# Slot attention between two passes: one table set, products in PSUM, the last tile's values slot tile by slot tile

## The chip, the cores and the metric

The kernel runs on all 8 cores of one Trainium2 chip. Each core executes the same program and writes its own 128 of the 1024 output rows. The metric is the device time of the slowest core in microseconds (us); lower is better. A timed run gives one such number, and a profiled run gives the span of every core and a record of every instruction of one core.

The engines are TensorE (PE, matrix products and transposes, whose results go to PSUM), ScalarE (ACT, functions from a table set that has to be loaded), VectorE (DVE) and GpSimd (POOL), beside the DMA queues. Each takes its instructions in program order and waits at a semaphore until another engine has counted it up.

## The reference, cut to what matters

Four blocks follow each other: slot attention, a mixture of small experts, cross attention, a second mixture. The change touches only the first. There the 1024 rows of x are the slots, and the context has 6404 rows of 128.

```python
x = x + tanh(g_xattn[0]) * L0_xattn(layernorm(x), ctx_1024, ...)
Pn = rmsnorm(P, input_norm_w);  k_proj = Pn @ Wk.T;  v_proj = Pn @ Wv.T
for _ in range(3):
    sn = rmsnorm(slots, slot_norm_w)
    scores = (sn @ Wq.T) @ k_proj.T * SCALE
    attn = softmax(scores, axis=-2)                  # over the slots
    attn = attn / (attn.sum(-1, keepdims=True) + EPS)  # over the context
    slots = gru_cell(attn @ v_proj, slots, ...)
# gru_cell(x, h):
r = sigmoid(xr + hr); z = sigmoid(xz + hz)
n = tanh(xn + r * hn)
return (1.0 - z) * n + z * h
```

The next pass needs the slots of the one before, since every context row is normalised over all slots. Each core therefore computes passes 1 and 2 for all 1024 slots, and only in pass 3 keeps its own 128.

## The kernel before, in words

Everything lies transposed: a slot is a column, its 128 features are the partitions. The 6404 context rows make `UT` = 51 tiles of 128. In a pass, tile j gets six products for its scores (L658 to L660, two halves of 512 slots, each product split in fp16 into high and low parts), a maximum on VectorE (L896), an exponential with its sum on ScalarE (L784), and 24 products for the values, 8 slot tiles times three parts (L668, L672, L679), which add up in PSUM banks 4 to 6 over the whole pass. The column 129 of each accumulator is the sum by which the slot is divided. The passes are written out by hand, one program for each engine, and nothing else sets their order.

Between two passes the work is a chain in small steps, of which each engine's list names its own:

- VectorE divides the sums: three additions and a reciprocal (`den`, L937, L939), then scales the accumulators of slot tiles 0 to 2 and 6, 7 into `n_t` (L943). ScalarE scales tiles 3 to 5 (L822).
- TensorE transposes the 8 tiles (L741), and ScalarE copies them back in two halves (`u_t`, L825).
- The gates are fp32 products with 512 columns (`gate`, L700). Each gate sums a part from the slots and a part from the update in PSUM. The slots' parts of the gates r and z are computed beside the last two tiles (`early_gates`). GH is the slots' part of the candidate; its half 1 (`GH + 1`, bank 7) is computed ahead of the transposes and its half 0 behind them. Then come, for each half, the update's parts GR, GZ, GN.
- ScalarE takes the sigmoids of r (L828), z (L833) and -z (L834), the last being 1 - z. VectorE multiplies r with GH (L946) and adds GN (L950). ScalarE takes the tanh (L816). GpSimd multiplies z with the slots (L881). VectorE multiplies the candidate with 1 - z (L954) and adds the two (L956): these are the new slots.
- `SlotQueries` makes the next pass's queries: ScalarE squares (L177), TensorE averages (L173) and projects (L169), ScalarE takes the logarithm and the exponential of -1/2 of it (`roots`, L183, L186), VectorE scales (L192), ScalarE rounds to fp16 (`highs`, L198) and VectorE takes the rest (`lows`, L203).

`keep_awake` (L61) and the zero products at L694 are fillers: 10 behind the gates and 18 ahead of a pass's first scores. The 18 also clear the accumulators.

## Time and profile before

| | |
|---|---|
| time, median of 3 runs | 866.59 us (862.67 to 867.59) |
| profiled execution, its own time | 866.42 us |
| span of its slowest core | 864.7 us (all cores 858.4 to 864.7) |
| TensorE busy | 817.3 us, 95% |
| VectorE busy | 598.1 us, 69% |
| ScalarE busy | 491.4 us, 57% |
| GpSimd busy | 462.8 us, 54% |
| mean granted TensorE clock, slowest core | 0.994 |

Busy times are sums over the whole span. Between two passes the chain goes from engine to engine, and there the share of an engine says little. A timeline row has the start, the duration of the row (of all its instructions, if several are merged), the instruction and how often, and in brackets the idle time of the engine just before it, with what ended it. A wait shows as that idle time. The end of a product is modelled, and instructions on one engine overlap by some tens of nanoseconds.

### The profile page before, as it was taken

Reading aid. Unit: us, or ns where it says so; the run is one execution under the profiler, and the core shown is the slowest. Engines: PE = TensorE matmul, PEld = TensorE weight load, DVE = VectorE, ACT = ScalarE, POOL = GpSimd, SP = SyncE. Lnnn points to the kernel's source line nnn. Section 1 sums busy time; section 2 is a strip of 40 time slices with the busy share of each in tenths; the row PEclk is TensorE's granted clock in tenths of the full one; section 3 lists DMA queues with packets and bytes.
Section 4 is the critical chain, followed back from the end, with each engine's and each line's share of the span. In section 5 each row is a group of like instructions: output and inputs, shape, how many; then the busy total and the mean of one; then the engine's idle time right before and its main releaser. Section 6 shows DMA issues by size and latency. Waiting matters only on the chain. (4 is left out here: it accounts for less than half of the span.)

```text
span 864.7 us, 16781 instructions; the slowest of 8 cores (858.4 to 864.7 us)
## 1 busy us (share of the span) xinstructions
PE 817.3 (95%) x6145; PEld 490.6 (57%) x6165; DVE 598.1 (69%) x1295; ACT 491.4 (57%) x1012; POOL 462.8 (54%) x579
## 2 busy tenths in 40 slices
PE   3679999999999999999999989999999999999998
PEld 1556767665567667644444657655444444444458
DVE  5859999995799999849998459685566276521123
ACT  4756666666566666668998554434333433444442
POOL 3437777761477777515887006545544544555630
PEclk9899999999999999999999999999999999999999
DMA  8900000000000000000000700000000000000000
GB/s 209 281 20 2 2 1 2 2 3 1 1 2 2 2 1 2 2 1 1 2 2 1 254 39 2 1 1 2 1 1 1 1 0 1 1 1 2 0 1 4
DMA packets 11265, 18.37 MB, mean 21 GB/s; under 512 B 944, under 2 KB 10672, under 8 KB 10800
## 3 DMA queue, kind: packets, MB, share of 16 engines
q1 hardware_dynamic: 11184, 17.32, 6.7%
q8 instruction: 48, 0.79, 0.4%
q14 instruction: 33, 0.27, 0.1%
HBM read 17.25 MB, written 0.07 MB: 20 GB/s over the span
## 5 line engine op out<-in xcount | busy, mean ns | idle before, releaser
L1501 POOL TENSOR_TENSOR x_exps_lo<-x_exps 128x512 f16<-128x512 f32 (+2 forms) x204 | 171.3, 843 | 180.8 <-ACT x_exps L1485 141.3
L1485 ACT ACTIVATE x_exps<-ps 128x512 f32<-128x512 f32 (+2 forms) x255 | 130.1, 512 | 181.1 <-PE ps L1418 180.6
L876 POOL TENSOR_TENSOR slot_exps_lo<-slot_exps 128x832 f16<-128x832 f32 (+1 forms) x102 | 158.0, 1549 | 83.2 <-ACT slot_exps L784 83.2
L896 DVE TENSOR_REDUCE slot_mx<-ps 128x1 f32<-128x1024 f32 x153 | 185.9, 1215 | 14.5 <-PE ps L660 13.9
L784 ACT ACTIVATE slot_exps<-ps,slot_nb 128x1024 f32<-128x1024 f32 x153 | 168.8, 1103 | 11.8 <-DVE slot_nb L899 10.3
L1523 DVE TENSOR_REDUCE run_max<-ps 128x1 f32<-128x512 f32 (+1 forms) x208 | 130.4, 665 | 51.9 <-PE ps L1391 49.7
L790 ACT ACTIVATE slot_vh<-ctx_rows,slot_rec 128x129 f16<-128x129 f32 x153 | 61.3, 401 | 103.6 <-DVE slot_rec L907 103.6
L658 PE MATMUL ps<-slot_qh,ctx_rms_t_hi 128*128 128x512 f16 x306 | 116.2, 380 | 3.7 <-ACT slot_exps L784 3.1
L659 PE MATMUL ps<-slot_ql,ctx_rms_t_hi 128*128 128x512 f16 x306 | 116.0, 379 | 0.0
L660 PE MATMUL ps<-slot_qh,ctx_rms_t_lo 128*128 128x512 f16 x306 | 116.0, 379 | 0.0
L913 DVE TENSOR_TENSOR slot_exps_lo<-slot_exps 128x192 f16<-128x192 f32 (+1 forms) x102 | 97.8, 959 | 0.0
L1514 DVE TENSOR_TENSOR x_exps_lo<-x_exps 128x512 f16<-128x512 f32 (+1 forms) x51 | 33.3, 652 | 83.9 <-PE ps L1430 73.0
L1428 PE MATMUL ps<-x_exps,ctx_ln_rows 128*128 128x512 bf16 (+2 forms) x254 | 86.7, 342 | 1.2
L1418 PE MATMUL ps<-q_shifted_hi,ctx_ln_t 128*128 128x512 f16 (+2 forms) x255 | 85.7, 336 | 0.0
L1430 PE MATMUL ps<-x_exps_lo,ctx_ln_rows 128*128 128x512 f16 (+2 forms) x255 | 85.3, 334 | 0.3 <-POOL x_exps_lo L1501 0.2
L1417 PE MATMUL ps<-q_shifted_lo,ctx_ln_t 128*128 128x512 f16 (+2 forms) x255 | 85.5, 336 | 0.0
L1416 PE MATMUL ps<-q_shifted_hi,ctx_ln_t 128*128 128x512 f16 (+2 forms) x255 | 85.3, 335 | 0.1
L672 PE MATMUL ps<-slot_vl,slot_exps 128*128 128x129 f16 x867 | 75.1, 221 | 6.0 <-POOL slot_vl L869 1.0
L1427 PE MATMUL ps<-x_exps,ctx_ln_rows 128*128 128x512 bf16 (+2 forms) x236 | 80.1, 339 | 0.0
L668 PE MATMUL ps<-slot_vh,slot_exps 128*128 128x129 f16 x867 | 74.4, 221 | 0.1
L679 PE MATMUL ps<-slot_vh,slot_exps_lo 128*128 128x129 f16 x867 | 74.4, 221 | 0.0
L1391 PE MATMUL ps<-ctx_ln_t,q_hi 128*128 128x512 f16 (+1 forms) x208 | 69.3, 372 | 0.9 <-ACT q_hi L1464 0.5
(236 smaller groups left out, 1223.9 us busy)
## 6 DMA issues: line engine op xcount, KB each, us to landing
ffn_w<-in_ffn_w SPq DMA_DIRECT2D x1, 6144.0 KB, 21.7
ffn_w<-in_ffn_w SPq DMA_DIRECT2D x1, 4224.0 KB, 21.0
ctx_rows<-in_ctx SPq DMA_DIRECT2D x1, 1024.0 KB, 11.5
ctx_rows<-in_ctx SPq DMA_DIRECT2D x1, 896.0 KB, 10.3
ctx_rows<-in_ctx SPq DMA_DIRECT2D x1, 768.0 KB, 7.2
slot_w<-in_slot_w SPq DMA_DIRECT2D x1, 576.0 KB, 9.9
x_rows<-in_x SPq DMA_DIRECT2D x1, 512.0 KB, 7.1
ctx_rows<-in_ctx SPq DMA_DIRECT2D x1, 512.0 KB, 8.9
```

The costliest lines, as they stand in the source:

```text
L658: pe.matmul(o, k.pth[:, tile(j)], qh[:, half(h)], start=True, stop=False)
L659: pe.matmul(o, k.pth[:, tile(j)], ql[:, half(h)], start=False, stop=False)
L660: ins = pe.matmul(o, k.ptl[:, tile(j)], qh[:, half(h)], start=False, stop=True)
L784: act.activation(e[:, j % R, :].rearrange("p (h n) -> p h n", h=2), ps[:, b:b + 2, :], ACT.Exp, bias=nb[:, j % R, :], accum_out=sums[:, j ...
L876: pool.tensor_tensor(el[:, q, at], e[:, q, at], top(e[:, q, at]), ALU.subtract).then_inc(el_ready, 1)
L896: m_chain(dve.tensor_reduce(mx[:, q, :], ps[:, b:b + 2, :], AX.XY, ALU.max))
L913: dve.tensor_tensor(el[:, q, at], e[:, q, at], top(e[:, q, at]), ALU.subtract)
L1418: pe.matmul(o, k.n_t[:, j, 1, :], qh[:, b, w], start=False, stop=True).then_inc(s_ready, 1)
L1428: pe.matmul(o, k.n_rows[:, j, 1, :], eh, start=False, stop=False)
L1485: act.activation(e[:, u % R, 0:w], ps[:, u % NSB, 0:w], ACT.Exp).then_inc(exp_done, 1)
L1501: pool.tensor_tensor(el[:, q, 0:w], e[:, q, 0:w], top(e[:, q, 0:w]), ALU.subtract).then_inc(pool_low, 1)
L1523: dve.tensor_reduce(runmax[:, h, g:g + 1], ps[:, bank(use), 0:keys], AX.X, ALU.max).then_inc(side_free, 1)
```

## The change

All edits lie in `slot_attention` and `SlotQueries.roots`. The logarithm and exponential of the next queries come from one table set, and each half does both before the other half starts. The sigmoid of -z is gone; GpSimd computes 1 - z from z ahead of the product z times slots. The tanh goes to the PSUM banks of the gate r, and its product with 1 - z stays there. The first half's last two steps on VectorE are put between those of the second half. The last context tile's values go slot tile by slot tile, and after tiles 2, 5 and 7 a semaphore lets VectorE divide that bank. Both products GH move behind the transposes, and half 0 of it behind GR. The first scores of a pass take the high parts first and the low parts last. The fillers at the head of passes 2 and 3 are 9, and those behind the gates wait for z in place of r.

```diff
@@ -184 +183,0 @@
-        for h in range(2):
@@ -587 +586 @@
-    den_ready = k.sem("sg_den")
+    den_ready, zn_ready, nz_ready, acc_done, gh_ps = (k.sem(f"sg_{n}") for n in ("den", "zn", "nz", "acc", "gh_ps"))
@@ -595 +594 @@
-    AWAKE, AWAKE_GATES, AWAKE_LAST = 18, 10, 5
+    AWAKE, AWAKE_GATES, AWAKE_LAST = 9, 10, 5
@@ -616,0 +616,3 @@
+    def dens_before(it):
+        return 3 * it
@@ -620,0 +623,2 @@
+    LAST_OF_BANK = (2, 5, 7)
@@ -652,0 +657,11 @@
+                    if j == 0 and it:
+                        for h in range(2):
+                            pe.wait_ge(sq.high, 2 * it + h - 1)
+                            o = ps[:, pair(it, j) + h, :]
+                            pe.matmul(o, k.pth[:, tile(j)], qh[:, half(h)], start=True, stop=False)
+                            pe.matmul(o, k.ptl[:, tile(j)], qh[:, half(h)], start=False, stop=False)
+                        for h in range(2):
+                            pe.wait_ge(sq.low, 2 * it + h + 1)
+                            ins = pe.matmul(ps[:, pair(it, j) + h, :], k.pth[:, tile(j)], ql[:, half(h)], start=False, stop=True)
+                        ins.then_inc(s_ready, 1)
+                        return
@@ -656 +671 @@
-                            pe.wait_ge(sq.low, it * 2 + h + 1)
+                            pe.wait_ge(sq.low, h + 1)
@@ -662,0 +678,13 @@
+                def last_values():
+                    j, q = UT - 1, (UT - 1) % R
+                    pe.wait_ge(vh_ready, n0 + j + 1)
+                    pe.wait_ge(vl_ready, n0 + j + 1)
+                    pe.wait_ge(el_ready, n0 + j + 1)
+                    for i in range(TT):
+                        pe.matmul(acc[i], top(e[:, q, tile(i)]), vh[:, q, :], start=False, stop=False, skip_group_check=True)
+                        pe.matmul(acc[i], top(e[:, q, tile(i)]), vl[:, q, :], start=False, stop=False, skip_group_check=True)
+                        ins = pe.matmul(acc[i], el[:, q, tile(i)], vh[:, q, :], start=False, stop=False, skip_group_check=True)
+                        if i in LAST_OF_BANK:
+                            ins.then_inc(acc_done, 1)
+                    pe.sem_inc(pv_done, 1)
@@ -728 +756,4 @@
-                        values(j)
+                        if j == UT - 1:
+                            last_values()
+                        else:
+                            values(j)
@@ -733,2 +763,0 @@
-                    pe.wait_ge(nt_done, sum(LN_COUNT[:it + 1]))
-                    gate(GH, 2, 1, True, True, True)
@@ -737,3 +766,4 @@
-                    by_act = sum(u_on_act(m) for m in range(max(i + 1, 3 if i < 4 else 6)))
-                    pe.wait_ge(u_dve, u_before(it, False) + (1 if own else max(i + 1, 3 if i < 4 else 6) - by_act))
-                    if by_act and not own:
+                    copied = 1 if own else max(i + 1, 3 if i < 4 else 6)
+                    by_act = 0 if own else sum(u_on_act(m) for m in range(copied))
+                    pe.wait_ge(u_dve, u_before(it, False) + copied - by_act)
+                    if by_act:
@@ -744 +774,6 @@
-                gate(GH, 2, 0, True, True, True)
+                if own:
+                    gate(GH, 2, 0, True, True, True)
+                else:
+                    pe.wait_ge(nt_done, sum(LN_COUNT[:it + 1]))
+                    gate(GH, 2, 1, True, True, True)
@@ -747,0 +783,2 @@
+                    if h == 0 and not own:
+                        gate(GH, 2, 0, True, True, True).then_inc(gh_ps, 1)
@@ -751,2 +788,2 @@
-                pe.wait_ge(r_ready, gates_before(it) + 1)
-                keep_awake(k, pe, GR, AWAKE_GATES)
+                pe.wait_ge(z_ready, gates_before(it) + 1)
+                keep_awake(k, pe, GZ, AWAKE_GATES)
@@ -761 +798 @@
-                    act.preload_act_table(ACT.Ln)
+                    act.preload_act_table_set("natural_log_exp_and_others")
@@ -816 +853 @@
-                    act.activation(n_t[:, at], hn_r[:, at], ACT.Tanh, bias=k.cols[:, C_BIN:C_BIN + 1]).then_inc(n_ready, 1)
+                    act.activation(ps[:, GR + h, 0:width], hn_r[:, at], ACT.Tanh, bias=k.cols[:, C_BIN:C_BIN + 1]).then_inc(n_ready, 1)
@@ -819 +855,0 @@
-                    act.wait_ge(den_ready, it + 1)
@@ -821,0 +858 @@
+                            act.wait_ge(den_ready, dens_before(it) + i // 3 + 1)
@@ -834 +870,0 @@
-                    act.activation(z_not[:, at], ps[:, GZ + h, 0:width], ACT.Sigmoid, bias=k.zbias_neg[:, :], scale=-1.0)
@@ -881 +917,2 @@
-                    pool.tensor_tensor(t[1][:, at], t[1][:, at], slots[:, at], ALU.mult).then_inc(zh_ready, 1)
+                    pool.tensor_scalar(t[5][:, at], t[1][:, at], -1.0, 1.0, ALU.mult, ALU.add).then_inc(zn_ready, 1)
+                    pool.tensor_tensor(t[3][:, at], t[1][:, at], slots[:, at], ALU.mult).then_inc(zh_ready, 1)
@@ -931 +968,2 @@
-                r, zh, hn_r, n_t, u_t, z_not = t
+                r, z, hn_r, zh, u_t, z_not = t
+                n_t = zh
@@ -933,2 +971,5 @@
-                dve.wait_ge(pv_done, n0 + UT)
-                for n in range(1 if own else 3):
+                def denominators(n):
+                    if own:
+                        dve.wait_ge(pv_done, n0 + UT)
+                    else:
+                        dve.wait_ge(acc_done, 3 * it + n + 1)
@@ -935,0 +977 @@
+                    of = slice(3 * n, 3 * n + m)
@@ -937,6 +979,6 @@
-                    ins = dve.tensor_scalar(den[:, 0, 3 * n:3 * n + m], sums_n, SLOT_EPS * VAL_SCALE, None, ALU.add)
-                g_chain(ins)
-                dve.reciprocal(den[:, 1, 0:len(tiles(it))], den[:, 0, 0:len(tiles(it))]).then_inc(den_ready, 1)
-                dve.wait_ge(den_ready, it + 1)
-                for i in tiles(it):
-                    if own or not u_on_act(i):
+                    g_chain(dve.tensor_scalar(den[:, 0, of], sums_n, SLOT_EPS * VAL_SCALE, None, ALU.add))
+                    dve.reciprocal(den[:, 1, of], den[:, 0, of]).then_inc(den_ready, 1)
+                def averages(n):
+                    dve.wait_ge(den_ready, dens_before(it) + n + 1)
+                    for i in range(3 * n, min(3 * n + 3, len(tiles(it)))):
                        dve.tensor_scalar(n_t[:, tile(i)], acc[i][:, 0:D], den[:, 1, i:i + 1], None, ALU.mult).then_inc(u_dve, 1)
@@ -943,0 +986,21 @@
+                denominators(0)
+                if not own:
+                    denominators(1)
+                averages(0)
+                if not own:
+                    denominators(2)
+                    averages(2)
+                def less_z(h):
+                    dve.wait_ge(n_ready, g0 + h + 1)
+                    dve.wait_ge(zn_ready, g0 + h + 1)
+                    n = ps[:, GR + h, 0:width]
+                    dve.tensor_tensor(n, n, z_not[:, halves(it)[h]], ALU.mult).then_inc(nz_ready, 1)
+                def new_slots(h):
+                    dve.wait_ge(nz_ready, g0 + h + 1)
+                    dve.wait_ge(zh_ready, g0 + h + 1)
+                    at = halves(it)[h]
+                    dve.tensor_tensor(slots[:, at], ps[:, GR + h, 0:width], zh[:, at], ALU.add).then_inc(slots_ready, 1)
@@ -945,0 +1009,2 @@
+                    if not own:
+                        dve.wait_ge(gh_ps, it + 1)
@@ -948,0 +1014,2 @@
+                    if h:
+                        less_z(h - 1)
@@ -951,6 +1018,4 @@
-                for h, at in enumerate(halves(it)):
-                    dve.wait_ge(n_ready, g0 + h + 1)
-                    g_chain(dve.tensor_tensor(hn_r[:, at], n_t[:, at], z_not[:, at], ALU.mult))
-                    dve.wait_ge(zh_ready, g0 + h + 1)
-                    dve.tensor_tensor(slots[:, at], hn_r[:, at], zh[:, at], ALU.add).then_inc(slots_ready, 1)
+                    if h:
+                        new_slots(h - 1)
+                less_z(len(halves(it)) - 1)
+                new_slots(len(halves(it)) - 1)
```

On TensorE, from the last context tile of a pass to the end of the gates. `slot_vh,slot_exps` are value products, `slots_t,slot_w` is a gate's part from the slots, and `slot_exps_lo,slot_wvi` one from the update. Before, from the last tile's values on:

```order
L668 MATMUL ps<-slot_vh,slot_exps 128x129 [waits sm_vh]
L668 MATMUL ps<-slot_vh,slot_exps 128x129 x7
L672 MATMUL ps<-slot_vl,slot_exps 128x129 [waits sm_vl]
L672 MATMUL ps<-slot_vl,slot_exps 128x129 x7
L679 MATMUL ps<-slot_vh,slot_exps_lo 128x129 [waits sm_el]
L679 MATMUL ps<-slot_vh,slot_exps_lo 128x129 x7
L700 MATMUL ps<-slots_t,slot_w 128x512 [waits cn_nt_done]
L741 MATMUL ps<-ident,slot_exps 128x128 [waits sg_u_dve] x3
L741 MATMUL ps<-ident,slot_exps 128x128 [waits sg_u_act,sg_u_dve] x5
L700 MATMUL ps<-slots_t,slot_w 128x512
L700 MATMUL ps<-slot_exps_lo,slot_wvi 128x512 [waits sg_ut_sb]
L700 MATMUL ps<-slot_exps_lo,slot_wvi 128x512 x2
```

After, from slot tile 7 of the last context tile on (slot tiles 0 to 6 have the same three rows each ahead of it):

```order
L684 MATMUL ps<-slot_vh,slot_exps 128x129
L685 MATMUL ps<-slot_vl,slot_exps 128x129
L686 MATMUL ps<-slot_vh,slot_exps_lo 128x129
L771 MATMUL ps<-ident,slot_exps 128x128 [waits sg_u_dve] x3
L771 MATMUL ps<-ident,slot_exps 128x128 [waits sg_u_act,sg_u_dve] x5
L728 MATMUL ps<-slots_t,slot_w 128x512 [waits cn_nt_done]
L728 MATMUL ps<-slot_exps_lo,slot_wvi 128x512 [waits sg_ut_sb]
L728 MATMUL ps<-slots_t,slot_w 128x512
L728 MATMUL ps<-slot_exps_lo,slot_wvi 128x512 x2
L728 MATMUL ps<-slot_exps_lo,slot_wvi 128x512 [waits sg_ut_sb]
L728 MATMUL ps<-slot_exps_lo,slot_wvi 128x512 x2
```

The product that stood ahead of the transposes has gone behind them, and the other slots' part stands behind the first gate of the update.

On ScalarE, from the second half's sigmoid of r to the first rounding of the queries. Before:

```order
L828 ACTIVATE slot_exps<-ps,gru_bias_sum 128x512 [waits sg_r_ps]
L816 ACTIVATE slot_exps<-slot_exps,cols_sb 128x512 [waits sg_rh]
L833 ACTIVATE slot_exps<-ps,gru_bias_sum 128x512 [waits sg_z_ps]
L834 ACTIVATE slot_exps_lo<-ps,gru_z_bias_less 128x512
L816 ACTIVATE slot_exps<-slot_exps,cols_sb 128x512 [waits sg_rh]
L761 ACT_TABLE_LOAD
L177 ACTIVATE slot_exps<-slots_t 128x512 [waits sq_slots] x2
L183 ACTIVATE slot_exps<-ps,eps_1e 128x512 [waits sq_ss] x2
L186 ACT_TABLE_LOAD
L186 ACTIVATE slot_exps<-slot_exps 128x512 [waits sq_log] x2
```

After:

```order
L865 ACTIVATE slot_exps<-ps,gru_bias_sum 128x512 [waits sg_r_ps]
L853 ACTIVATE ps<-slot_exps,cols_sb 128x512 [waits sg_rh]
L870 ACTIVATE slot_exps<-ps,gru_bias_sum 128x512 [waits sg_z_ps]
L853 ACTIVATE ps<-slot_exps,cols_sb 128x512 [waits sg_rh]
L798 ACT_TABLE_LOAD
L177 ACTIVATE slot_exps<-slots_t 128x512 [waits sq_slots] x2
L183 ACTIVATE slot_exps<-ps,eps_1e 128x512 [waits sq_ss]
L185 ACTIVATE slot_exps<-slot_exps 128x512 [waits sq_log]
L183 ACTIVATE slot_exps<-ps,eps_1e 128x512 [waits sq_ss]
L185 ACTIVATE slot_exps<-slot_exps 128x512 [waits sq_log]
```

The sigmoid into `slot_exps_lo` and the second table load are gone, the tanh writes `ps`, and the logarithms and exponentials alternate.

On VectorE, from the accumulators' scaling (its last rows) to the new slots. Before:

```order
L946 SCALAR_TENSOR_TENSOR slot_exps<-ps,cols_sb,slot_exps 128x512 [waits sg_r]
L950 TENSOR_TENSOR slot_exps<-ps,slot_exps 128x512 [waits sg_n_ps,sg_dve]
L946 SCALAR_TENSOR_TENSOR slot_exps<-ps,cols_sb,slot_exps 128x512 [waits sg_r]
L950 TENSOR_TENSOR slot_exps<-ps,slot_exps 128x512 [waits sg_n_ps,sg_dve]
L954 TENSOR_TENSOR slot_exps<-slot_exps,slot_exps_lo 128x512 [waits sg_n]
L956 TENSOR_TENSOR slots_t<-slot_exps 128x512 [waits sg_zh,sg_dve]
L954 TENSOR_TENSOR slot_exps<-slot_exps,slot_exps_lo 128x512 [waits sg_n]
L956 TENSOR_TENSOR slots_t<-slot_exps 128x512 [waits sg_zh,sg_dve]
```

After:

```order
L1011 SCALAR_TENSOR_TENSOR slot_exps<-ps,cols_sb,slot_exps 128x512 [waits sg_gh_ps,sg_r]
L1017 TENSOR_TENSOR slot_exps<-ps,slot_exps 128x512 [waits sg_n_ps,sg_dve]
L1011 SCALAR_TENSOR_TENSOR slot_exps<-ps,cols_sb,slot_exps 128x512 [waits sg_gh_ps,sg_r]
L999 TENSOR_TENSOR ps<-ps,slot_exps_lo 128x512 [waits sg_zn,sg_n,sg_dve]
L1017 TENSOR_TENSOR slot_exps<-ps,slot_exps 128x512 [waits sg_n_ps]
L1005 TENSOR_TENSOR slots_t<-ps,slot_exps 128x512 [waits sg_zh,sg_nz]
L999 TENSOR_TENSOR ps<-ps,slot_exps_lo 128x512 [waits sg_zn,sg_n]
L1005 TENSOR_TENSOR slots_t<-ps,slot_exps 128x512 [waits sg_zh,sg_nz]
```

The first half's product stands ahead of the second half's addition (L1017), and the first half's new slots right behind it.

## Rows read from the trace of the kernel before

**Rows 1.** Busy time by window, slowest core; columns us, busy per engine, granted clock, DMA

```profile
200.90:223.46 22.56, 21.08 (x92) 9.71 (x91) 10.81 (x22) 14.71 (x23) 2.55 (x2) 1.00 0.00 0
```

**Rows 2.** Timeline of TensorE, first change of pass: start us, us, instruction, idle before

```profile
200.90 0.62 PE L668 MATMUL ps<-slot_vh,slot_exps 128*128 128x129 f16 x8
...
203.95 1.09 PE L741 MATMUL ps<-ident,slot_exps 128*128 128x128 f32 x8 [0.61 <-ACT slot_exps L822]
...
205.74 5.31 PE L700 MATMUL ps<-slot_exps_lo,slot_wvi 128*128 128x512 f32 x12
210.89 2.32 PE L61 MATMUL ps<-zero_h 128*128 128x512 f16 x10
...
214.89 2.15 PE L173 MATMUL ps<-slot_exps,mean_w 128*128 128x512 f32 x4
...
217.74 4.05 PE L694 MATMUL ps<-zero_h 128*128 128x512 f16 x18
...
223.04 0.38 PE L660 MATMUL ps<-slot_qh,ctx_rms_t_lo 128*128 128x512 f16 x1
```

**Rows 3.** Timeline of ScalarE, same stretch

```profile
203.03 0.88 ACT L822 ACTIVATE slot_exps<-ps,slot_den 128x128 f32<-128x128 f32 x3 [3.01 <-DVE slot_den L939]
...
211.89 0.72 ACT L816 ACTIVATE slot_exps<-slot_exps,cols_sb 128x512 f32<-128x512 f32 x1
...
213.92 0.63 ACT L177 ACTIVATE slot_exps<-slots_t 128x512 f32<-128x512 f32 x1
...
215.95 0.69 ACT L183 ACTIVATE slot_exps<-ps,eps_1e 128x512 f32<-128x512 f32 x1
...
217.79 1.28 ACT L186 ACT_TABLE_LOAD   x1
219.08 1.15 ACT L186 ACTIVATE slot_exps<-slot_exps 128x512 f32<-128x512 f32 x2
220.53 1.29 ACT L198 ACTIVATE slot_qh<-slot_exps 128x512 f16<-128x512 f32 x2 [0.30 <-DVE slot_exps L192]
```

**Rows 4.** Timeline of VectorE, same stretch

```profile
202.46 0.29 DVE L937 TENSOR_SCALAR slot_den<-ps 128x3 f32<-128x3 f32 x3 [2.73 <-PE ps L679]
...
203.03 1.39 DVE L943 TENSOR_SCALAR slot_exps<-ps,slot_den 128x128 f32<-128x128 f32 x5
...
211.16 0.69 DVE L950 TENSOR_TENSOR slot_exps<-ps,slot_exps 128x512 f32<-128x512 f32 x1 [0.32 <-PE ps L700]
211.77 1.38 DVE L954 TENSOR_TENSOR slot_exps<-slot_exps,slot_exps_lo 128x512 f32<-128x512 f32 x1
...
219.74 1.41 DVE L192 SCALAR_TENSOR_TENSOR slot_exps<-ps,win_scaled,slot_exps 128x512 f32<-128x512 f32 x2 [4.54 <-ACT slot_exps L186]
221.19 1.35 DVE L203 TENSOR_TENSOR slot_ql<-slot_exps,slot_qh 128x512 f16<-128x512 f32 x2
223.46 1.23 DVE L896 TENSOR_REDUCE slot_mx<-ps 128x1 f32<-128x1024 f32 x1 [0.92 <-PE ps L660]
```

**Rows 5.** Timeline of GpSimd, same stretch

```profile
211.33 1.28 POOL L881 TENSOR_TENSOR slot_exps<-slot_exps,slots_t 128x512 f32<-128x512 f32 x1 [1.63 <-ACT slot_exps L833]
```

**Rows 6.** Groups by shape, GpSimd: count, busy us, mean ns, idle before

```profile
L302 POOL TENSOR_SCALAR ctx_rows<-ctx_rows,ctx_rms_v 128x128 f32<-128x128 f32 x20 | 11.7, 607 | 24.3 <-DVE ctx_rms_v L363 24.2
...
L307 POOL TENSOR_SCALAR ctx_ln_rows<-x_rows,n_rms_scale 128x128 f32<-128x128 f32 x8 | 3.5, 454 | 0.0
```

**Rows 7.** Timeline of all engines, end of the last pass

```profile
476.94 0.36 ACT L833 ACTIVATE slot_exps<-ps,gru_bias_sum 128x128 f32<-128x128 f32 x1
...
477.10 2.33 PE L61 MATMUL ps<-zero_h 128*128 128x512 f16 x10
...
479.27 0.27 PE L754 MATMUL ps<-ident,slots_t 128*128 128x128 f32 x1
```

**Rows 8.** Busy time by window, ahead of the passes

```profile
43.30:45.30 2.00, 0.01 (x1) 0.00 (x0) 0.00 (x0) 1.99 (x4) 0.00 (x0) 1.00 0.45 186
46.10:49.80 3.70, 3.70 (x28) 3.48 (x26) 2.35 (x4) 2.25 (x6) 0.00 (x0) 0.55 0.00 0
```

## The prediction

> **What bounds the kernel now.** I read three views in this order: the page for the shares, the busy time by window for the change of pass, and the timelines of the four engines there. The page gives TensorE 95%, so a step in the middle of a pass counts only if it makes TensorE wait. Between passes 1 and 2 the window from the first value product of the last tile to the first maximum of the next pass is 22.56 us, and in it TensorE is busy 21.08 us [rows 1]. That number deceives: of it, 10 and 18 products are fillers, 2.3 and 4.05 us [rows 2]. What sets the end there is one chain from engine to engine. The change of pass between 2 and 3 has the same length within 0.01 us, so each us counts twice. The third pass ends with the same chain 128 columns wide.
>
> The hand-overs that I use all stand in these rows. An fp32 gate of 512 columns takes (210.89 - 205.74)/6 = 0.858 us. Its result is used 1.06 us after its start by ScalarE (214.89 to 215.95), and 1.13 us after by VectorE (the last gate starts at 205.74 + 5 x 0.858 = 210.03, L950 at 211.16). VectorE to ScalarE is 0.73 us start to start (211.16 to 211.89) [rows 2 to 4].
>
> **The change part by part, on the clock of the first change of pass.**
>
> *Last tile and division.* Eight products take 0.62 us with their tail, about 0.057 us each [rows 2]; 24 of them and a tail fill the 1.56 us from 200.90 to VectorE's start at 202.46 [rows 4]. None waited, so one wait for all three inputs costs nothing. Bank 1 is complete six products before the end, at 202.12 in place of 202.46. VectorE then scales slot tiles 0 to 2 from about 202.4 (one small addition, a hand-over and one issue of the reciprocal behind it), not from 203.03. A scaling issues every 0.26 us, so the third ends at 203.25 and the transposes start at 203.30 where they started at 203.95: 0.65 us won. The last bank's division now comes between the scalings, so slot tile 7 ends at 204.20. The eighth transpose starts at 204.25 (before 203.95 + 7 x 0.116 = 204.77), and the gates can begin at 204.37. ScalarE's scalings and copies move forward with it and bind nothing.
>
> *Gates.* Before, half 1 of GH ran while TensorE had nothing else (it still waited 0.61 us behind it [rows 2]) and seven products stood behind the transposes. Now eight do. The last one starts at 204.37 + 7 x 0.858 = 210.38, before at 210.03: 0.35 us later. The 0.5 us won ahead of the gates is given back with 0.86 us.
>
> *VectorE's order.* The second half's sigmoid of r follows its gate (208.66) at 209.72, the multiplication starts at 210.44 and lasts 0.75 (as L192, two of them in 1.41, issued 0.66 apart [rows 4]), and now the first half's product with 1 - z comes next, at 211.23, and holds the addition of half 1 until 211.84; it would have been ready at 211.51. Before it started at 211.16. So the addition is 0.68 us late, and the tanh, the first table load and the first square too: 214.60 for 213.92 [rows 3].
>
> *Products in PSUM.* L954, with both operands in SBUF, took 1.38 us beside GpSimd's product, which ran from 211.33 to 212.61; L950, with one operand in PSUM, took 0.69 us in the same stretch [rows 4, 5]. The new product reads and writes PSUM. No row shows VectorE or ScalarE writing PSUM. For VectorE the bounds are 0.69 and 1.38 us; I take 0.69, the row with the PSUM operand. At 1.38 the addition of half 1 is 0.69 us later again. For the tanh into PSUM the bounds are 0.63 us, from the square, and 0.81, as far above 0.72; I take 0.72 [rows 3]. The first half's slots come at 213.14, which is early enough. The second's are at 212.57 + 0.75, 0.69, 0.04 and 0.69 = 214.74, before ScalarE can take their square (215.18). So what the contention cost before is not what binds any longer.
>
> *1 - z on GpSimd.* Two new instructions of 128x512 in front of the products with the slots. Both sides: 0.45 us, if the size cost nothing (L307), and 4 x 0.607 = 2.43 us, if all of it grew (L302) [rows 6]. The nearest row in size is the two-input product, 1.28 us [rows 5]; I take 1.3. z of half 1 is there at 211.54, so the second product ends at 211.58 + 1.3 + 1.27 = 214.15, in time for the last addition at 214.05 within 0.1. Up to 1.87 us the cost is nil, because the logarithm of half 1 waits for the exponential of half 0 anyway. At 2.43 the second product ends at 216.15 and the chain loses 1.1 us.
>
> The Trainium skill speaks against this move: GPSIMD Engine Reference, Engine selection, sends elementwise work to VectorE and puts GpSimd at about half its speed for two inputs, near line rate for one; its Performance section has 512 elements of a tight loop at 769 ns. By an estimate from that page the instruction would take about 0.8 us, and the sum would be as it is.
>
> *The removed sigmoid* was 0.68 us twice on ScalarE, beside TensorE's gates, with idle time around it: nothing.
>
> *One table set.* The load between logarithm and exponential was 1.28 us with nothing beside it (217.79 to 219.08) [rows 3]. Now: mean square of half 0 at 215.28 (214.60 + 0.63 + 0.05), logarithm at 216.34, its exponential at 217.05, logarithm of half 1 at 217.60 (its mean square, from TensorE at 216.2, is ready at 217.26), its exponential at 218.31.
>
> *To the first maximum.* With the hand-overs of before, scaling of half 1 0.66 us after its exponential (219.08 to 219.74) at 218.97, rounding 0.79 us later (219.74 to 220.53) at 219.76, its rest 0.69 us later at 220.45. Before, the second rest started at 221.19 + 0.66 = 221.85, its first product at 222.60 (0.75 later), and two more products of 0.22 led to the last at 223.04 and the maximum at 223.46 [rows 2, 4]. Now the low part is the last product alone: 220.45 + 0.75 = 221.20, maximum at 221.62. The reorder gives 0.44 us of that.
>
> *Fillers.* The 10 end at 213.4, the first projection waits for them 0.3 us, off the chain, since the square is at 214.60. The 9 run 217.9 to 219.9; with 18 they would run to 221.8 and hold the first scores. Their halving earns nothing of its own, it keeps the gain.
>
> Each change of pass: 223.46 - 221.62 = 1.84 us less.
>
> *End of pass 3.* The fillers wait for z in place of r: z ends at 476.94 + 0.36 = 477.30, so they start at 477.35, not 477.10, and TensorE's transposition of the slots, which waited for the fillers, starts 0.25 us later [rows 7]. 1 - z (0.45 to 0.61 us at this width) hides behind those fillers.
>
> Sum: 866.42 - 2 x 1.84 + 0.25 = 863.0 us for the profiled execution; the median of the runs is 0.17 above that execution, less than I can tell. The forecast is 863.0, 0.4% faster.
>
> **The rivals.**
>
> *GpSimd or PSUM dearer.* With 2.43 us for 1 - z the gain is 0.75 us each: 865.2. With 1.38 us for the product in PSUM it is 1.15 each: 864.4. For: GpSimd has now 2.5 us a half in a row, and no row shows the size. Against: L950's row.
>
> *The gates and VectorE's order don't cost.* If the last gate's result or the addition is not late by the 0.68 us (the first half's product slips behind, or the transposes come earlier than worked out), the gain is 2.5 us each: 861.7. For: the losses are differences of modelled ends. Against: eight products in a row are arithmetic.
>
> *A table load is dearer than its row.* The load's row ends at 217.79 + 1.28 = 219.07, and the exponential starts at 219.08 [rows 3]; behind the load nothing is hidden. ScalarE: Activation LUTs in the Trainium skill, section What ACT_TABLE_LOAD costs, has about 2.66 us for a switch, with a drain of 1.38. The trace does not bear it out: there is 0.01 us behind the load. Were as much again hidden ahead of it, another 1.28 us by the row would go each time: 860.4.
>
> *Slower: TensorE's clock.* Before the passes, after 2.00 us without work, the granted clock fell, and a fully busy stretch of 3.70 us ran at a mean of 0.55, mostly at 1.2 GHz; that is 1.67 us of work lost [rows 8]. In the change of pass it is 1.00 throughout [rows 1], at 2.4 GHz. The change widens the idle time ahead of the transposes to 0.9 us, leaves 0.9 ahead of the mean squares and halves the fillers. One such fall in each change of pass takes the gain away (866.3). With a second one at the head of the pass it is 2 x (3.34 - 1.84) + 0.25 = 3.2 us slower: 869.6. For: it is what the fillers are there for. Against: no idle time comes near 2 us.
>
> *That it doesn't do what it says:* a load that stays would leave 0.56 us each, 865.6; the listed instructions have one less, so I give it nothing.
>
> **How the numbers follow.** Forecast 0.62, own range 861.8 to 864.4. Dearer GpSimd or PSUM 0.16, no cost in gates and order 0.12, dearer load 0.05, clock 0.05. The range for 8 in 10 takes in the first three and the spread of the timed runs: 860.0 to 866.5. A measurement of this kernel can tell about 0.5%, 4.3 us, from no change. Faster by more needs 862.1 or less: the cheap gates, the dearer load and a fifth of the forecast, 0.12 + 0.05 + 0.12 = 0.29. Slower by more needs 870.7: half of the clock case and a little for what I don't see, 0.04. Within: 0.67.
>
> **What would show it.** Per change of pass, last tile's first value product to first maximum 20.7 us; transposes 2.4 us after that product (before 3.05); the last gate 9.5 us after it (9.13); VectorE's addition of half 1 at 10.9 (10.26); one table load after the tanh, none after the logarithm; GpSimd's 1 - z below 1.9 us; PSUM product 0.7 us; last score product alone behind the low part. Wrong would be: a clock below 1.00, the first square waiting for the slots, the addition of half 1 not held by the first half's product, or a length off by more than 0.7 us.

## The result, and the profile after

The median went from 866.93 to 862.54 us over 18 runs each. In some executions, whatever the kernel, the four cores of a die or all eight run behind pass 3 at a lower clock and take 20 us or more longer; I call the other cores and executions undisturbed, and compare only them. Their ratio is 0.9953 (95% interval 0.9941 to 0.9964), 4.1 us less with an interval of 3.1 to 5.1. The prediction had 863.0 us.

The window from the last tile's first value product to the next pass's first maximum was 22.56 us in [rows 1]. The busy time of the changed kernel in that window, on its slowest core (columns: us, then busy us and instructions of TensorE, its weight loads, VectorE, ScalarE and GpSimd, the granted clock, DMA share, GB/s):

```profile
198.27:219.03 20.76, 19.02 (x83) 9.05 (x82) 10.54 (x24) 12.11 (x20) 3.71 (x4) 1.00 0.00 0
```

It is 20.76 us long where I had worked out 20.72, at a granted clock of 1.00. To compare many kernels and all 8 cores I use one length from here on, **the change of pass**: from the end of the last slots' part that is computed beside the passes (its modelled end lies 0.17 us behind the first value product) to the next pass's first maximum. Before it is 22.38 to 22.41 us on 8 cores and in both changes, after 20.58 to 20.61.

The span by stages, medians of the 8 cores of one profiled execution each, read from the timelines:

| stage | before | after |
|---|---|---|
| to the first maximum of pass 1 | 50.2 us (47.3 to 53.8) | 48.9 us (47.2 to 51.1) |
| pass 1, pass 2 | 147.3, 147.2 | 147.3, 147.2 |
| change of pass, twice | 22.40 | 20.59 |
| pass 3, to its division | 81.5 | 81.2 |
| end of pass 3, to the sum with x | 4.95 | 5.20 |
| the rest | 385.1 | 385.1 |

So 2 x 1.81 - 0.25 + 0.3 to 0.4 make 3.7 to 3.8 us, inside the measured interval. The stretch ahead of pass 1 differs from core to core with the clock there, by 6.5 us before and 3.9 after. The spans of the two slowest cores, 864.7 and 858.3, differ by 6.4 us, of which 2.7 lie ahead of pass 1 (53.8 and 51.1); they are no measure of the change.

TensorE after, the answer to [rows 2]; the timeline's columns are as there:

```profile
199.58 0.22 PE L686 MATMUL ps<-slot_vh,slot_exps_lo 128*128 128x129 f16 x1
200.68 1.24 PE L771 MATMUL ps<-ident,slot_exps 128*128 128x128 f32 x8 [0.88 <-DVE slot_exps L985]
...
204.33 4.45 PE L728 MATMUL ps<-slot_exps_lo,slot_wvi 128*128 128x512 f32 x10
...
212.62 1.98 PE L173 MATMUL ps<-slot_exps,mean_w 128*128 128x512 f32 x4 [0.82 <-ACT slot_exps L177]
...
215.30 2.11 PE L722 MATMUL ps<-zero_h 128*128 128x512 f16 x9
...
218.32 0.68 PE L665 MATMUL ps<-slot_ql,ctx_rms_t_hi 128*128 128x512 f16 x2
```

The transposes start 2.41 us after the first value product (198.27), as worked out (2.40). The last gate is the fifth of the group at 204.33, so it starts at 207.76, 9.49 after it (9.48). The fillers end before the low parts of the first scores are ready. ScalarE and VectorE, the answers to [rows 3, 4]:

```profile
209.94 0.69 ACT L853 ACTIVATE ps<-slot_exps,cols_sb 128x512 f32<-128x512 f32 x1 [0.95 <-DVE slot_exps L1017]
210.65 1.28 ACT L798 ACT_TABLE_LOAD   x1
211.94 1.15 ACT L177 ACTIVATE slot_exps<-slots_t 128x512 f32<-128x512 f32 x2
213.79 0.69 ACT L183 ACTIVATE slot_exps<-ps,eps_1e 128x512 f32<-128x512 f32 x1 [0.70 <-PE ps L173]
214.50 0.63 ACT L185 ACTIVATE slot_exps<-slot_exps 128x512 f32<-128x512 f32 x1
215.04 0.67 ACT L183 ACTIVATE slot_exps<-ps,eps_1e 128x512 f32<-128x512 f32 x1
215.74 0.63 ACT L185 ACTIVATE slot_exps<-slot_exps 128x512 f32<-128x512 f32 x1
```

```profile
199.78 0.84 DVE L985 TENSOR_SCALAR slot_exps<-ps,slot_den 128x128 f32<-128x128 f32 x3
...
208.62 0.70 DVE L999 TENSOR_TENSOR ps<-ps,slot_exps_lo 128x512 f32<-128x512 f32 x1
209.22 0.68 DVE L1017 TENSOR_TENSOR slot_exps<-ps,slot_exps 128x512 f32<-128x512 f32 x1
...
210.66 0.70 DVE L999 TENSOR_TENSOR ps<-ps,slot_exps_lo 128x512 f32<-128x512 f32 x1 [0.16 <-ACT ps L853]
211.40 0.69 DVE L1005 TENSOR_TENSOR slots_t<-ps,slot_exps 128x512 f32<-128x512 f32 x1
...
219.03 1.22 DVE L933 TENSOR_REDUCE slot_mx<-ps 128x1 f32<-128x1024 f32 x1 [0.48 <-PE ps L665]
```

One load is left, and logarithm and exponential alternate. The addition of half 1 (L1017 at 209.22, 10.95 after the first value product; 10.94 was expected) starts only when the first half's product (L999) has been issued. That product, which reads and writes PSUM, takes 0.70 us. The second half's slots are there at 212.09, and the second square starts behind the first, not behind them. GpSimd, the answer to [rows 5]:

```profile
206.17 0.62 POOL L917 TENSOR_SCALAR slot_exps_lo<-slot_exps 128x512 f32<-128x512 f32 x1 [9.99 <-ACT slot_exps L870]
206.75 1.27 POOL L918 TENSOR_TENSOR slot_exps<-slot_exps,slots_t 128x512 f32<-128x512 f32 x1
209.08 0.62 POOL L917 TENSOR_SCALAR slot_exps_lo<-slot_exps 128x512 f32<-128x512 f32 x1 [1.06 <-ACT slot_exps L870]
209.66 1.28 POOL L918 TENSOR_TENSOR slot_exps<-slot_exps,slots_t 128x512 f32<-128x512 f32 x1
```

1 - z takes 0.62 us, where I had 1.3 with bounds of 0.45 and 2.43. The one-input instruction of 512 columns costs little more than those of 128 columns in [rows 6], which read a per-partition operand besides. It is below the estimate of about 0.8 us that the prediction drew from the Trainium skill, GPSIMD Engine Reference, section Performance versus the Vector engine, and nearer to it than to my 1.3. At the end of pass 3 (all engines; the answer to [rows 7]) the fillers begin with z and hold the slots' transposition, 0.25 us in that stage's length:

```profile
470.33 0.36 ACT L870 ACTIVATE slot_exps<-ps,gru_bias_sum 128x128 f32<-128x128 f32 x1
...
470.74 2.33 PE L61 MATMUL ps<-zero_h 128*128 128x512 f16 x10 [0.27 <-ACT slot_exps L870]
...
472.91 0.27 PE L791 MATMUL ps<-ident,slots_t 128*128 128x128 f32 x1
```

### The profile page after: what moved, and what is told of

Read it like the earlier page. It is cut to its first block and busy times, and to the rows that moved or that the text cites. A ratio compares the mean times of both kernels' runs of the same rounds, so it can differ in the third digit from the quotient of the medians.

```text
span 858.3 us, 16778 instructions; the slowest of 8 cores (854.2 to 858.3 us)
## 1 busy us (share of the span) xinstructions
PE 813.6 (95%) x6147; PEld 488.3 (57%) x6147; DVE 597.4 (70%) x1299; ACT 485.8 (57%) x1005; POOL 464.9 (54%) x584
## 5 line engine op out<-in xcount | busy, mean ns | idle before, releaser
L912 POOL TENSOR_TENSOR slot_exps_lo<-slot_exps 128x832 f16<-128x832 f32 (+1 forms) x102 | 157.9, 1548 | 81.6 <-ACT slot_exps L821 81.6
L1492 PE MATMUL ps<-x_exps,ctx_ln_rows 128*128 128x512 bf16 (+2 forms) x255 | 87.5, 343 | 0.0
L1493 PE MATMUL ps<-x_exps,ctx_ln_rows 128*128 128x512 bf16 (+2 forms) x255 | 87.1, 341 | 0.0
## 6 DMA issues: line engine op xcount, KB each, us to landing
ffn_w<-in_ffn_w SPq DMA_DIRECT2D x1, 6144.0 KB, 21.9
```

The lines of the kernel that those rows point to most:

```text
L912: pool.tensor_tensor(el[:, q, at], e[:, q, at], top(e[:, q, at]), ALU.subtract).then_inc(el_ready, 1)
L1492: pe.matmul(o, k.n_rows[:, j, 0, :], eh, start=j == 0, stop=False)
L1493: pe.matmul(o, k.n_rows[:, j, 1, :], eh, start=False, stop=False)
```

## The experiments

Each figure is the change of pass in us, the same to 0.04 us on all cores and in both changes where no range is given.

| kernel | what it is | expected | measured |
|---|---|---|---|
| before, after | | | 22.40, 20.59 |
| e1 | before, one table set | 22.1 | 22.05 |
| e2 | e1 with 9 fillers | 20.6 | 20.57 |
| e11 | e2 with the order of the first scores | 20.1 | 20.14 |
| e3 | after, GH half 1 ahead | 20.0 | 20.10 |
| e4 | after, addition first | 20.26 | 20.28 |
| e5 | after, 18 fillers | 22.2 | 22.24 |
| e6 | after, products in SBUF | 20.6 to 20.8 | 20.63 |
| e7 | after, last tile by kind | 20.8 | 20.91 |
| e8 | after, no fillers | 20.6, or over 22 | 20.59, and 21.7 to 21.9 in 3 of 16 |
| e9 | after, 1 - z four times | 21.7 | 22.39, and 23.9 to 24.1 in 8 of 16 |
| e10 | e3 and e4 together | 19.8 | 19.79 |
| e12 | e10 once more, for its time | | 19.79 |

### Which part makes the gain: the table set, the fillers, the score order

e1 takes one loop line out of the kernel before, so that the two functions alternate, and loads one table set for both. e2 changes a number as well, e11 the order of the first scores too:

```diff
             act.activation(... ACT.Ln, bias=self.k.eps6[:, :]).then_inc(self.log, 1)
-        for h in range(2):
...
-                    act.preload_act_table(ACT.Ln)
+                    act.preload_act_table_set("natural_log_exp_and_others")
# e2 and e11 besides:
-    AWAKE, AWAKE_GATES, AWAKE_LAST = 18, 10, 5
+    AWAKE, AWAKE_GATES, AWAKE_LAST = 9, 10, 5
# e11 besides: the branch "if j == 0 and it:" of the change, in scores(j)
```

> The kernel before with one edit: logarithm and exponential of the queries from one table set, each half doing both in turn; 18 fillers as before. The length of a change of pass (last tile's first value product to the next pass's first maximum) was 22.40 us before and 20.59 us with the whole change. Chain theory: the load of 1.28 us goes, but the 18 fillers in front of the scores then end later than the queries are ready and hold the first scores: about 22.1 us. Rival, that the fillers never bind: about 20.6 us. Rival, that a load costs 2.66 us in all: with fillers in the way it can't be seen here.

> The kernel before with the one table set and 9 fillers in place of 18, all else as before. Chain theory: 22.40 less 1.79, so 20.6 us per change of pass, as much as the whole change gives; what else the change does then sums to nothing. Rival, that the division by bank, the products in PSUM and the order on VectorE bring part of the gain: above 21.2 us. Rival, that a load costs 2.66 us in all: about 19.3 us.

> The kernel before with the one table set, 9 fillers and the first scores' low parts last, nothing else. Chain theory: 20.56 less the 0.44 us of the two products that no longer follow the last low part, so 20.1 us per change of pass, 0.5 us less than the whole change has, and no 0.25 us at the end of pass 3: 4.6 us less than the kernel before, ratio 0.995, as fast as the changed kernel. Rival, that the fillers end too late for the order to matter: 20.5 us.

TensorE in e1, head of pass 2:

```profile
212.57 4.05 PE L693 MATMUL ps<-zero_h 128*128 128x512 f16 x18
216.46 0.38 PE L657 MATMUL ps<-slot_qh,ctx_rms_t_hi 128*128 128x512 f16 x1
```

The scores follow the 18 fillers without idle time: they hold them. In e2 the fillers are gone in time, and TensorE waits 0.14 us for the queries:

```profile
212.56 2.10 PE L693 MATMUL ps<-zero_h 128*128 128x512 f16 x9
214.80 0.39 PE L657 MATMUL ps<-slot_qh,ctx_rms_t_hi 128*128 128x512 f16 x1
```

The first scores start 2.24 us after the fillers begin, in e1 3.89. So the one table set with its alternating steps brings 0.35 us alone, and with 9 fillers 1.83. The load's row is 1.28 us of that. The rest, 0.55, is about what one exponential adds (two take 1.15 in [rows 3]): half 0's no longer stands between half 1's logarithm and its exponential. The two weren't tried apart. With that and the first scores' order, e11 is at 20.14, 0.45 us better than the whole change. Everything else in the change together costs 0.45 us per change of pass.

The other way round, e5 puts the 18 fillers back into the changed kernel.

> The changed kernel with 18 fillers at the head of a pass in place of 9. Chain theory: they end some 1.9 us after the 9, and the six products of the first scores have to follow them: about 22.2 us per change of pass for 20.59. Rival, that the fillers' number doesn't matter since TensorE waits there anyway: 20.6 us.

It loses 1.65 us of the 1.81. Fillers don't shorten anything where TensorE waits, but 9 too many hold the chain.

### What the rest costs or brings: gates, VectorE's order, PSUM, the last tile

e3 puts one product back where it was:

```diff
+                    pe.wait_ge(nt_done, sum(LN_COUNT[:it + 1]))
+                    gate(GH, 2, 1, True, True, True)
                 for i in tiles(it):          # the transposes
...
-                else:
-                    pe.wait_ge(nt_done, sum(LN_COUNT[:it + 1]))
-                    gate(GH, 2, 1, True, True, True)
```

> The changed kernel with half 1 of GH back ahead of the transposes. Chain theory: it then runs while TensorE waits, the gates begin once the first half is copied, 0.57 us earlier, and everything behind them moves: 20.0 us for 20.59. Rival, that the copies on ScalarE or a later wait take its place: 20.4 us or more.

TensorE in e3:

```profile
199.72 1.08 PE L728 MATMUL ps<-slots_t,slot_w 128*128 128x512 f32 x2
200.76 1.24 PE L773 MATMUL ps<-ident,slot_exps 128*128 128x128 f32 x8
202.10 1.13 PE L728 MATMUL ps<-slot_exps_lo,slot_wvi 128*128 128x512 f32 x2
...
203.93 4.46 PE L728 MATMUL ps<-slot_exps_lo,slot_wvi 128*128 128x512 f32 x10
```

The product fills the time from 199.72 to 200.80 in which nothing else could run. The transposes start 2.4 us after the first value product as before, and the gates come 0.49 us earlier, a little less than my 0.57: the first gate starts 0.1 us after the transposes' end, when ScalarE has copied them.

e4 exchanges two steps of VectorE:

```diff
-                    if h:
-                        less_z(h - 1)
                     dve.wait_ge(n_ps, g0 + h + 1)
                     dve.tensor_tensor(hn_r[:, at], ps[:, GN + h, 0:width], hn_r[:, at], ALU.add).then_inc(rh_ready, 1)
                     if h:
+                        less_z(h - 1)
                         new_slots(h - 1)
```

> The changed kernel with VectorE's addition of the second half ahead of the first half's product with 1 - z. Chain theory: the addition starts when its gate is done, 0.33 us earlier (208.89 for 209.22 on the clock of the profile), and tanh, load and square follow: 20.26 us for 20.59. Rival, that the new slots of half 0 come late instead and hold the square: no less than 20.5 us.

0.31 us less: the addition waits for its gate alone. In e4, and in e10 and e12, which have this order too, pass 3 takes 81.6 us in place of 81.2 (see the end).

e6 keeps the tanh and its product in `hn_r`:

```diff
-                    act.activation(ps[:, GR + h, 0:width], hn_r[:, at], ACT.Tanh, ...)
+                    act.activation(hn_r[:, at], hn_r[:, at], ACT.Tanh, ...)
-                    n = ps[:, GR + h, 0:width]
+                    n = hn_r[:, halves(it)[h]]
...
-                    dve.tensor_tensor(slots[:, at], ps[:, GR + h, 0:width], zh[:, at], ALU.add).then_inc(slots_ready, 1)
+                    dve.tensor_tensor(slots[:, at], hn_r[:, at], zh[:, at], ALU.add).then_inc(slots_ready, 1)
```

> The changed kernel with the tanh and its product with 1 - z kept in SBUF. Chain theory: VectorE's products of two SBUF operands then stretch beside GpSimd's product, but the new slots of half 1 are some 0.1 us before the square can start and the next steps wait for half 0: 20.6 to 20.8 us for 20.59. Rival, that the PSUM placement is what pays: 21.2 us or more, the 0.69 us of one stretched product.

VectorE and GpSimd in e6:

```profile
210.54 1.75 DVE L1005 TENSOR_TENSOR slots_t<-slot_exps 128x512 f32<-128x512 f32 x1
212.21 0.68 DVE L999 TENSOR_TENSOR slot_exps<-slot_exps,slot_exps_lo 128x512 f32<-128x512 f32 x1
212.92 0.69 DVE L1005 TENSOR_TENSOR slots_t<-slot_exps 128x512 f32<-128x512 f32 x1
```

```profile
210.47 1.27 POOL L918 TENSOR_TENSOR slot_exps<-slot_exps,slots_t 128x512 f32<-128x512 f32 x1
```

The addition of two SBUF operands stretches to 1.75 us beside GpSimd's product, and ends 0.55 us after it; the same addition for half 1, with GpSimd done, takes 0.69. The chain loses 0.04 us: the stretching is still there and nearly off the chain.

e7 keeps the last tile's values in their old order:

```diff
+                    for i in range(TT):
                         pe.matmul(acc[i], top(e[:, q, tile(i)]), vl[:, q, :], ...)
+                    for i in range(TT):
                         ins = pe.matmul(acc[i], el[:, q, tile(i)], vh[:, q, :], ...)
```

> The changed kernel with the last tile's values in the old order (high, low, rest over all slot tiles), with the three semaphores of the banks kept. Chain theory: bank 1 is complete three to four products before the end, not six, bank 0 six, not fifteen; VectorE's scalings and the transposes start 0.2 to 0.3 us later and the gates with them: 20.8 us for 20.59. Rival, that the gates hide it: 20.6 us.

It costs 0.32 us where I had 0.2 to 0.3. The order by slot tile brings that much, and the other edits of the gates give it back.

### GpSimd's slack

```diff
-                    pool.tensor_scalar(t[5][:, at], t[1][:, at], -1.0, 1.0, ALU.mult, ALU.add).then_inc(zn_ready, 1)
+                    for n in range(4):
+                        if n:
+                            pool.wait_ge(zn_ready, 4 * (gates_before(it) + h) + n)
+                        pool.tensor_scalar(... the same ...).then_inc(zn_ready, 1)
...
-                    dve.wait_ge(zn_ready, g0 + h + 1)
+                    dve.wait_ge(zn_ready, 4 * (g0 + h + 1))
```

> The changed kernel with GpSimd computing 1 - z four times, each after a wait for the one before, about 2.4 to 2.5 us for 0.62. It shows whether the slack of the prediction is there. Chain theory, by the prediction's formula (free up to 1.87 us, beyond that twice the excess, since it stands in front of both halves' products): about 1.1 us more, 21.7 us for 20.59. Rival, that GpSimd stands off the chain whatever it takes: 20.6 us. Rival, that any lateness of the new slots counts fully: 23 us or more.

GpSimd in e9, and ScalarE behind it, on a core whose clock stayed at 1.00:

```profile
202.57 2.73 POOL L920 TENSOR_SCALAR slot_exps_lo<-slot_exps 128x512 f32<-128x512 f32 x4 [9.98 <-ACT slot_exps L870]
205.26 1.28 POOL L921 TENSOR_TENSOR slot_exps<-slot_exps,slots_t 128x512 f32<-128x512 f32 x1
206.50 2.72 POOL L920 TENSOR_SCALAR slot_exps_lo<-slot_exps 128x512 f32<-128x512 f32 x4
209.19 1.26 POOL L921 TENSOR_TENSOR slot_exps<-slot_exps,slots_t 128x512 f32<-128x512 f32 x1
```

```profile
208.76 0.63 ACT L177 ACTIVATE slot_exps<-slots_t 128x512 f32<-128x512 f32 x1
211.28 0.63 ACT L177 ACTIVATE slot_exps<-slots_t 128x512 f32<-128x512 f32 x1 [1.90 <-DVE slots_t L1008]
211.82 0.67 ACT L183 ACTIVATE slot_exps<-ps,eps_1e 128x512 f32<-128x512 f32 x1
```

The four took 2.73 us, not the 2.4 to 2.5 I had put in. With 2.73 the prediction's rule gives 2 x (2.73 - 1.87) = 1.7 us, and 22.39 - 20.59 = 1.80 was measured. The second square now waits for the slots. The first logarithm also stands behind it in ScalarE's order, which I had not counted. In half of the changes of pass the clock fell besides.

### TensorE's clock

e8 has 3 fillers at the head of a pass (they clear the accumulators) and none behind the gates:

```diff
-    AWAKE, AWAKE_GATES, AWAKE_LAST = 9, 10, 5
+    AWAKE, AWAKE_GATES, AWAKE_LAST = 3, 0, 5
```

> The changed kernel with no filler behind the gates and only the 3 at the head of a pass that clear the accumulators. Chain theory: no filler of the changed kernel binds in a change of pass, so 20.6 us as with them, if the granted clock stays at 1.00; the end of the last pass gets 0.6 us shorter. Clock theory: TensorE's idle time grows to 3 us ahead of the mean squares and 2 us ahead of the scores, the granted clock falls to half in or behind the change of pass, and the next stretch of some 4 us costs 1.5 us or more each time.

In 13 of 16 changes of pass the length is 20.58 to 20.60, as with fillers, and the end of pass 3 up to the sum with x is 0.5 us shorter (4.67). In three (core 6 in the first, cores 2 and 3 in the second) it is 21.91, 21.74 and 21.69. TensorE and the window of core 2:

```profile
371.80 1.88 PE L728 MATMUL ps<-slot_exps_lo,slot_wvi 128*128 128x512 f32 x4
375.54 1.10 PE L169 MATMUL ps<-slots_t,slot_wqk 128*128 128x512 f32 x2 [1.86 <-DVE slots_t L1005]
377.51 3.50 PE L173 MATMUL ps<-slot_exps,mean_w 128*128 128x512 f32 x4 [0.88 <-ACT slot_exps L177]
```

```profile
378.20:381.40 3.20, 3.20 (x5) 1.33 (x4) 0.67 (x1) 1.67 (x3) 0.00 (x0) 0.52 0.00 0
```

After idle times of 1.86 and 0.88 us the four mean-square products (two instructions of one gate's size) take 3.50 us for 1.98, at a granted clock of 0.52, mostly at 1.2 GHz. What one fall costs is 1.1 to 1.3 us. In the changed kernel with its fillers none of 16 did this, and none of 96 in e3, e4, e6, e7, e10 and e12, which have the same 10 and 9.

The end of pass 3 pays more. On core 0 of e8, TensorE's transposition of the new slots, the nine fillers ahead of the next block (all kernels have these), and the window in them:

```profile
469.47 0.30 PE L791 MATMUL ps<-ident,slots_t 128*128 128x128 f32 x1 [1.88 <-DVE slots_t L1005]
470.46 3.77 PE L61 MATMUL ps<-zero_h 128*128 128x512 f16 x9 [0.70 <-PEq L642]
```

```profile
470.70:474.00 3.30, 3.30 (x9) 1.19 (x8) 0.91 (x5) 1.58 (x2) 0.00 (x0) 0.52 0.88 283
```

The changed kernel has 2.10 us for the same nine. The clock fell there on six of the eight cores of e8, and the first transposition of the next block that reads `f_h` came 1.4 to 3.1 us later than in the changed kernel, behind a saving of 0.5. With the 4 fillers that e10 and e12 keep in this place (below), no core of the two did this.

So the fillers earn nothing while the clock stays and insure against a fall. In e9 the 10 and 9 fillers were there, but GpSimd's delay left TensorE idle for 0.93 and 1.40 us around one product, and 8 of 16 changes fell and took another 1.5 to 1.7 us.

### Both savings together

e10 is e3 and e4 in one, with 4 fillers in place of 10 at the end of pass 3 alone.

> The changed kernel with half 1 of GH ahead of the transposes, the addition ahead of the first half's product with 1 - z, and 4 in place of 10 fillers at the end of pass 3. If the two savings add up (0.49 and 0.32 us): 19.8 us per change of pass for 20.59, and 0.6 us less at the end of pass 3; pass 3 itself may be 0.4 us longer than in the changed kernel, as it was with the addition first. In all 5.6 us less than the kernel before, a ratio near 0.9935. Rival, that the second saving is hidden by the first: 20.1 us.

```profile
199.08:218.87 19.79, 19.41 (x83) 8.77 (x80) 10.54 (x23) 12.22 (x20) 3.71 (x4) 1.00 0.00 0
```

That is the change of pass on core 6 of e10. It is 19.79 us on all cores, and the end of pass 3 is 4.69 us. By stages e10 takes 5.2 us less than the kernel before in the changes of pass and 0.25 in the end of pass 3, nothing in pass 3.

The same kernel was run once more for its time.

> The kernel of e10_both once more, for its time: its changes of pass were 19.79 us, its end of pass 3 4.69 us, pass 3 81.6 us, which makes 5.5 us less than the kernel before by stages. Chain theory: the median shows them, 861 us for 866.9 and a ratio near 0.9937. Rival, that what the stages save is given back in the run as a whole: 863 us or more.

Its changes of pass are those of e10. Executions with all eight cores undisturbed are too few for a ratio: 859.05 us for e10, none for e12, 864.42 and 866.16 for the kernel before beside e10, 864.62 beside e12. So the forecast median of 861 us can't be told. The spans of single undisturbed cores are many, and I compare each set with that of the kernel before on the same chip; the differences are good to about 1 us:

| kernel | mean span (cores) | kernel before | difference | by the stages |
|---|---|---|---|---|
| e10 | 855.2 us (38) | 860.6 us (62) | 5.4 | 5.5 |
| e12 | 855.2 us (36) | 860.6 us (52) | 5.5 | 5.5 |
| e11 | 855.6 us (22) | 860.6 us (62) | 5.0 | 4.5 |

So what the stages of e10 save arrives in the whole run. The ratio of times on record for e11, 1.0175, has disturbed executions on e11's side alone and says nothing of the kernel. Against the changed kernel there are the stages only: twice 0.80 us and 0.5 at the end of pass 3, less the 0.4 that pass 3 is longer, make e10 1.7 us faster.

## Why the prediction was right

The prediction took the change as one chain with hand-overs read from rows, and the sum, 3.4 us, lies in the measured interval. Step by step:

- **Last tile and division**: transposes at 2.41 us (2.40). Shown by e7: without the order 0.32 us later.
- **Gates**: eight products behind the transposes, last at 9.49 (9.48). e3 takes the added one out and gains 0.49.
- **VectorE's order**: the addition at 10.95 (10.94), held by the first half's product. e4 gains 0.31, expected 0.33.
- **Products in PSUM**: 0.70 us for 0.69 taken, of bounds to 1.38; the tanh into PSUM 0.68 to 0.69 for 0.72. e6 shows that even with the stretched addition the chain loses only 0.04.
- **1 - z on GpSimd**: mis-sized. I took 1.3 us, it is 0.62. It had no weight, because up to 1.87 us was free. That limit held in e9, within 0.1 us once the four instructions' own 2.73 us is put in.
- **One table set**: from the first square (211.94) to the scaling of half 1 (216.41) 4.47 us, 4.37 expected; before it was 6.48. It is the load's 1.28 us and the alternation's 0.55. The rival of a dearer load falls: e2 gives 20.57, not 19.3, and behind the remaining load the square starts at once (210.65 + 1.28 = 211.93, then 211.94).
- **Fillers**: halving keeps the gain (e1, e5), as written.
- **Each change of pass**: 1.81 us for 1.84. **End of pass 3**: 0.25 for 0.25.
- **Missed**: pass 3 became 0.3 to 0.4 us shorter, about a tenth of the gain. The prediction had nothing there; without this the stages come to 3.4 us, its own sum.
- **The clock rival** did not come up in the changed kernel, but it is real. I had argued that idle times stay well short of the 2.00 us of [rows 8]. That argument was weak: in e9 idle times of 0.93 and 1.40 us with one product between them were enough in half of the cases, and e8 fell in three of 16 with 1.86 and 0.88. The price, 1.67 us, was near the measured 1.1 to 1.7.

What the prediction did not ask is which part earned the gain. It added up 1.84 us over all edits; e2 and e11 show that the one table set, half the fillers and the score order make 2.26, and that the gates' and VectorE's new places, less what the last tile's order brings, give 0.45 back. With both losses taken out, e10 is 0.35 us ahead of e11, about the 0.32 of the last tile's order. By these differences next to nothing in the change of pass is left for the products in PSUM, 1 - z on GpSimd and the removed sigmoid. Both losses stood in the prediction's own lines.

## What to carry to other kernels

When a chain between engines is changed in many places, write the end time of each hand-over and look for the edits whose line is a loss: two of them stood here in a change that was a gain. A product that nothing waits for belongs where its engine is idle anyway, and an instruction that the next engine waits for goes ahead of one that it doesn't. Fillers have to end before the chain arrives; take their number again each time the chain gets shorter, and keep enough of them, since the clock can fall on one core and stay on another that runs the same instructions.

## What the runs showed that I had not expected

- GpSimd's one-input instruction on 128x512 in fp32 takes 0.62 us alone, 0.30 us on 128x128; its product of two inputs 1.27 and 0.45.
- ScalarE and VectorE wrote PSUM as fast as SBUF: 0.68 to 0.69 us for the tanh (0.72 into SBUF), 0.70 for the product (0.68 to 0.69 in e6).
- A VectorE addition of two SBUF operands beside GpSimd's product ran 1.75 us in place of 0.69 (e6).
- The granted clock can fall in some of the cores and changes of pass and stay in others with the same instructions: 3 of 16 changes of pass and 6 of 8 cores behind pass 3 in e8, 8 of 16 in e9.
- Pass 3. The kernel before, e1, e2 and e11 have 0.22 us idle on VectorE at the ninth maximum of pass 3, for which the profile shows no reason; the kernel before:

```profile
404.90 0.16 DVE L907 RECIPROCAL slot_rec<-slot_sums 128x1 f32<-128x1 f32 x1
405.29 1.22 DVE L896 TENSOR_REDUCE slot_mx<-ps 128x1 f32<-128x1024 f32 x1 [0.22 <-issue]
```

The changed kernel at the same place has none:

```profile
398.66 0.16 DVE L944 RECIPROCAL slot_rec<-slot_sums 128x1 f32<-128x1 f32 x1
398.74 1.21 DVE L933 TENSOR_REDUCE slot_mx<-ps 128x1 f32<-128x1024 f32 x1
```

From there on the changed kernel is 0.3 us ahead, and at the end 0.37. e4, e10 and e12 lose as much one maximum earlier, where VectorE waits 0.28 us for TensorE ahead of the reciprocal. e3, e5, e6, e7 and e8 have the short pass. It goes with the program and not with the core, but which instruction's place decides it was not tried and stays open.
